# Batched recommender product: batch columns as TensorE's weights, embeddings with a column of ones as the moving operand

### Which function is being tuned?

```python
r_inputs: (1024, 12500)  uniform in [0, 1)
embeddings: (12500, 64)  normal

out = jnp.matmul(inputs, embeddings)
s = jnp.sum(inputs, axis=-1, keepdims=True)
out = jnp.where(s > 0, out / s, jnp.zeros_like(out))
```

### What does the change do?

The batch becomes the weights: each chunk is multiplied as 8 blocks of 128 batch columns, and the moving operand is the 64 embedding columns and a 65th of ones, so that column 64 of each product is the sum. Each block has a PSUM bank of its own, and the batch lies on the partitions of the result from the start. VectorE copies each tile's embeddings beside the ones and adds nothing. The chunk of 84 rows comes first, then 19 tiles of 4 chunks in a ring of 5 slots; the last 21 chunks have memory of their own and are loaded in three phases, by blocks of the batch: 4 blocks, then 2, then 2, each over all 21 chunks. After each phase its blocks are scaled, masked and stored. The ScalarE copies, the transposes and the StreamTranspose are gone.

```diff
-SIZES = [CHUNK_TILE] * BODY + [2] * 3 + [1] * 4
-SLOTS = 9
+BODY = 19
+SLOTS = 5
+GROUP = 21
+PHASES = [(4, [4, 4, 4, 3, 3, 3]), (2, [6, 6, 5, 4]), (2, [5, 4, 4, 3, 2, 2, 1])]
...
         @block.sync
...
+            sp.dma_start(head_x[0:FIRST_ROWS, :], source(head)).then_inc(head_landed, 16)
+            for n in range(BODY):
                 if n >= SLOTS:
                     sp.wait_ge(multiplied, n - SLOTS + 1)
-                    wait_added(sp, n - SLOTS)
...
+                sp.dma_start(ring[n % SLOTS][:], source(body[n])).then_inc(landed[n % SLOTS], 16)
+            for f in range(len(PHASES)):
+                for i, p in enumerate(phase[f]):
+                    at = piece_at(f, i)
+                    sp.dma_start(last_x[:, at:at + p[3]], source(p)).then_inc(phase_landed[f][i], 16)
+            for f in range(len(PHASES)):
+                js = blocks_of(f)
+                sp.wait_ge(result_ready, f + 1)
+                sp.dma_start(out[:, js.start * DIM:js.stop * DIM], result[:, js, :].rearrange("p j d -> p (j d)")
+                             ).then_inc(stored, 16)
...
         @block.tensor
...
-                for h in range(2):
-                    mm = nc.tensor.matmul(acc[DIM * h:DIM * (h + 1), :], slot(n)[0:k, c, BATCH:WIDTH],
-                                          slot(n)[0:k, c, HALF * h:HALF * (h + 1)],
-                                          start=n == 0 and c == 0, stop=n == LAST)
...
+            def multiply(f, x, e, first=False, last=False):
+                for j in range(PHASES[f][0]):
+                    mm = nc.tensor.matmul(product[:, FIRST_BLOCK[f] + j, 0:M], x[:, P * j:P * (j + 1)], e,
                                           start=first, stop=last)
                 return mm
...
+            for n in range(BODY):
+                pe.wait_ge(e_ready, n + 2)
+                for c in range(C):
+                    x = ring[n % SLOTS][:, c * BATCH:(c + 1) * BATCH]
+                    mm = multiply_all(x, ring_e[n % SLOTS][:, c, :])
                 mm.then_inc(multiplied, 1)
...
+            for f in range(len(PHASES)):
+                width = PHASES[f][0] * P
+                for i in range(len(phase[f])):
+                    pe.wait_ge(phase_landed[f][i], 16)
+                    for k in range(PHASES[f][1][i]):
+                        c = sum(PHASES[f][1][:i]) + k
+                        at = GROUP * DIM + GROUP * FIRST_BLOCK[f] * P + c * width
+                        mm = multiply(f, last_x[:, at:at + width], last_e[:, c, :], last=c == GROUP - 1)
+                mm.then_inc(product_ready[f], 1)
...
         @block.vector
...
+            for n in range(BODY):
+                dve.wait_ge(landed[n % SLOTS], 16 * (n // SLOTS + 1))
+                nc.vector.tensor_copy(ring_e[n % SLOTS][:, :, 0:DIM],
+                                      ring[n % SLOTS][:, C * BATCH:C * (BATCH + DIM)]
+                                      .rearrange("p (c d) -> p c d", d=DIM)).then_inc(e_ready, 1)
...
+            for f in range(len(PHASES)):
+                js, count = blocks_of(f), PHASES[f][0]
+                sums, products = product[:, js, DIM], product[:, js, 0:DIM]
+                dve.wait_ge(product_ready[f], 1)
+                nc.vector.reciprocal(inverse[:, js], sums).then_inc(scale_ready, 1)
+                nc.vector.tensor_scalar(positive[:, js], sums, 0.0, None, ALU.is_gt).then_inc(scale_ready, 1)
+                dve.wait_ge(scale_ready, 2 * f + 2)
+                nc.vector.tensor_tensor(scaled[:, js, :], products,
+                                        inverse[:, js].unsqueeze(2).broadcast_to((P, count, DIM)), ALU.mult
+                                        ).then_inc(scaled_ready, 1)
                 dve.wait_ge(scaled_ready, f + 1)
+                nc.vector.copy_predicated(result[:, js, :],
+                                          positive[:, js].unsqueeze(2).broadcast_to((P, count, DIM)),
+                                          scaled[:, js, :]).then_inc(result_ready, 1)
```

More of the change, by code:

```diff
@@ L5, with layout, add @@
 P = 128
-CHUNK_TILE = 4
-BODY = 22
-WIDE = 17
-SIZES = [CHUNK_TILE] * BODY + [2] * 3 + [1] * 4
-LAST_ROWS = 96
-SLOTS = 9
-ROWS_PADDED = P * (sum(SIZES) - 1) + LAST_ROWS
+BUCKETS = 12500
+BATCH = 1024
+DIM = 64
+BLOCKS = BATCH // P
+BANK = 512
+CHUNK_TILE = 4
+BODY = 19
+SLOTS = 5
+FIRST_ROWS = BUCKETS % P
+GROUP = 21
+PHASES = [(4, [4, 4, 4, 3, 3, 3]), (2, [6, 6, 5, 4]), (2, [5, 4, 4, 3, 2, 2, 1])]
+def layout():
+    parts, at = [], 0
+    def add(name, chunks, rows, width):
+        nonlocal at
+        parts.append((name, chunks, rows, width, at))
+        at += rows * width
+    add("head", 1, FIRST_ROWS, BATCH + DIM)
+    for _ in range(BODY):
+        add("body", CHUNK_TILE, P, CHUNK_TILE * (BATCH + DIM))
+    for f, (blocks, pieces) in enumerate(PHASES):
+        for i, c in enumerate(pieces):
+            add(f"phase{f}", c, P, c * blocks * P + (GROUP * DIM if f == 0 and i == 0 else 0))
+    return parts, at
 def rec_kernel(nc: bass.Bass, packed: bass.AP, out: bass.AP):
@@ L18, in rec_kernel @@
     ALU = mybir.AluOpType
[L19 to L28, removed]
-    C = CHUNK_TILE
[L30 to L33, removed]
+    M = DIM + 1
+    C = CHUNK_TILE
+    parts, _ = layout()
+    head = parts[0]
+    body = [p for p in parts if p[0] == "body"]
+    phase = [[p for p in parts if p[0] == f"phase{f}"] for f in range(len(PHASES))]
+    FIRST_BLOCK = [sum(b for b, _ in PHASES[:f]) for f in range(len(PHASES))]
     ctx = ExitStack()
@@ L80, in rec_kernel @@
         block = ctx.enter_context(nc.Block())
[L82 to L99, removed]
@@ L102, in wide_count, with piece_at @@
[L102 to L112, removed]
+        def piece_at(f, i):
+            if f == 0 and i == 0:
+                return 0
+            before = GROUP * FIRST_BLOCK[f] * P + sum(PHASES[f][1][:i]) * PHASES[f][0] * P
+            return GROUP * DIM + before
@@ L114, in _, with source, blocks_of @@
+        def source(p):
+            _, _, rows, width, at = p
+            return packed[at:at + rows * width].rearrange("(p w) -> p w", w=width)
+        def blocks_of(f):
+            return slice(FIRST_BLOCK[f], FIRST_BLOCK[f] + PHASES[f][0])
         @block.sync
         def _(sp):
-            for n in range(TILES):
+            sp.dma_start(head_x[0:FIRST_ROWS, :], source(head)).then_inc(head_landed, 16)
+            for n in range(BODY):
                 if n >= SLOTS:
                     sp.wait_ge(multiplied, n - SLOTS + 1)
-                    wait_added(sp, n - SLOTS)
[L120 to L127, removed]
+                sp.dma_start(ring[n % SLOTS][:], source(body[n])).then_inc(landed[n % SLOTS], 16)
[3 more added lines that the diff above has]
+                    sp.dma_start(last_x[:, at:at + p[3]], source(p)).then_inc(phase_landed[f][i], 16)
@@ L129, in _ @@
+            for f in range(len(PHASES)):
[3 more added lines that the diff above has]
+                             ).then_inc(stored, 16)
+            sp.wait_ge(stored, 16 * len(PHASES))
         @block.tensor
         def _(pe):
-            def multiply(n, c):
-                k = rows_of(n)
-                for h in range(2):
-                    mm = nc.tensor.matmul(acc[DIM * h:DIM * (h + 1), :], slot(n)[0:k, c, BATCH:WIDTH],
-                                          slot(n)[0:k, c, HALF * h:HALF * (h + 1)],
-                                          start=n == 0 and c == 0, stop=n == LAST)
-                return mm
@@ L144, in sum_rows @@
                                           start=first, stop=last)
                 return mm
[L147 to L154, removed]
-                mm.then_inc(multiplied, 1)
[L156 to L171, removed]
+            def multiply_all(x, e, first=False):
+                for f in range(len(PHASES)):
+                    js = blocks_of(f)
+                    mm = multiply(f, x[:, js.start * P:js.stop * P], e, first=first)
+                return mm
@@ new lines, in _ @@
+            pe.wait_ge(e_ready, 1)
+            multiply_all(head_x[0:FIRST_ROWS, 0:BATCH], head_e[0:FIRST_ROWS, 0, :], first=True)
+            for n in range(BODY):
[3 more added lines that the diff above has]
+                    mm = multiply_all(x, ring_e[n % SLOTS][:, c, :])
+                mm.then_inc(multiplied, 1)
+            pe.wait_ge(e_ready, BODY + 2)
+            for f in range(len(PHASES)):
[7 more added lines that the diff above has]
+                mm.then_inc(product_ready[f], 1)
@@ L173, in _ @@
         @block.vector
         def _(dve):
[L175 to L195, removed]
@@ L199, in _ @@
[L199 to L212, removed]
-                nc.vector.tensor_tensor(scaled[:, b, :], flip[f].rearrange("p (j d) -> p j d", d=DIM),
-                                        over_block(inverse, b), ALU.mult).then_inc(scaled_ready, 1)
-            dve.wait_ge(result_zeroed, 1)
-            for f, b in enumerate(parts):
-                dve.wait_ge(scaled_ready, f + 1)
```

(58 more changed lines are left out.)

40 lines of the change are left out of this document (16 added, 24 removed).

### Where does the old version spend its time?

How to read it: one execution, slowest core, us unless ns; L and a number is a source line. 1 busy time by engine, 2 the same in 40 slices (tenths; PEclk the granted TensorE clock), 3 DMA queues, 4 the chain that set the end, 5 groups by cost and what they waited for, 6 DMA issues and landing times.

```text
span 140.2 us, 1419 instructions
## 1 busy us (share of the span) xinstructions
PE 109.0 (78%) x628; PEld 31.9 (23%) x628; DVE 81.6 (58%) x44; ACT 1.9 (1%) x3; POOL 1.2 (1%) x8
## 2 busy tenths in 40 slices
PE   0019999979779878878878977977979977999880
PEld 0003222312212312312321321321323321232120
DVE  0000747746746846846845945945655955998633
ACT  3000000000000000000000000000000000000010
POOL 3000000000000000000000000000000000000000
PEclk9999999999999999999999999999999999999997
DMA  5999999999999999999999999999999999999302
GB/s 149 407 447 417 432 437 427 442 412 442 417 432 432 422 437 422 417 442 422 427 432 422 442 422 417 437 417 447 417 417 447 412 442 395 420 417 381 93 0 75
DMA packets 4438, 54.81 MB, mean 391 GB/s; under 512 B 496, under 2 KB 752, under 8 KB 1232
## 3 DMA queue, kind: packets, MB, share of 16 engines
q1 hardware_dynamic: 4288, 54.59, 92.7%
q10 hardware_dynamic: 144, 0.13, 0.3%
HBM read 54.45 MB, written 0.26 MB: 390 GB/s over the span
## 4 chain that ended last, share of the span: by engine, by line
DMA 85%; PE 8%; DVE 4%; issue 1%; SPq 0%; DVEq 0%
DMA ring<-in_packed_dram 85%; PE acc L134 6%; DVE wide_sum L182 2%; PE sum_ps L143 2%; DVE tail_sum L193 1%; PE flip L170 0%; DVE scaled L213 0%; DVE result L218 0%; SPq L121 0%; DVEq L36 0%; DVE positive L204 0%; DVEq L86 0%; SPq L110 0%
## 5 line engine op out<-in xcount | busy, mean ns | idle before, releaser
L134 PE MATMUL acc<-ring 128*64 128x512 f32 x392 | 92.7, 614 | 27.1 <-DMA ring<-in_packed_dram 27.1
L182 DVE TENSOR_TENSOR wide_sum<-wide_sum,ring 128x3072 f32<-128x3072 f32 x15 | 50.4, 3358 | 27.6 <-DMA ring<-in_packed_dram 27.6
L134 PEld LDWEIGHTS acc<-ring 128*64 128x64 f32 x392 | 26.6, 140 | 81.9 <-issue 54.0
L193 DVE TENSOR_TENSOR tail_sum<-tail_sum,ring 128x1024 f32<-128x1024 f32 x20 | 24.5, 1225 | 9.6 <-DMA ring<-in_packed_dram 8.9
L143 PE MATMUL sum_ps<-ring,ones 128*32 128x256 f32 (+1 forms) x200 | 16.0, 391 | 0.0
L182 DVE TENSOR_TENSOR wide_sum<-ring 128x3072 f32<-128x3072 f32 x1 | 3.4, 3358 | 15.0 <-DMA ring<-in_packed_dram 15.0
L143 PEld LDWEIGHTS sum_ps<-ring,ones 128*32 128x32 f32 (+1 forms) x200 | 3.9, 108 | 20.3 <-issue 20.3
L226 ACT COPY acc_sb<-acc 128x256 f32<-128x256 f32 x2 | 0.6, 376 | 133.2 <-PE acc L134 133.2
L193 DVE TENSOR_TENSOR tail_sum<-ring 128x1024 f32<-128x1024 f32 x1 | 1.2, 1226 | 1.8 <-DMA ring<-in_packed_dram 1.8
L200 DVE STREAM_TRANSPOSE turned<-sum_ps 128x256 f32<-128x256 f32 x1 | 0.5, 451 | 2.3 <-PE sum_ps L143 2.3
L143 PE MATMUL sum_ps<-wide_sum,ones 128*32 128x256 f32 x24 | 1.5, 379 | 0.0
(11 more groups left out here) (7 smaller groups left out, 0.8 us busy)
## 6 DMA issues: line engine op xcount, KB each, us to landing
ring<-in_packed_dram SPq DMA_DIRECT2D x22, 2176.0 KB, 42.1
ring<-in_packed_dram SPq DMA_DIRECT2D x3, 1088.0 KB, 37.3
ring<-in_packed_dram SPq DMA_DIRECT2D x3, 544.0 KB, 27.3
ring<-in_packed_dram SPq DMA_DIRECT2D x1, 408.0 KB, 19.8
out_dram<-result SPq DMA_DIRECT2D x1, 128.0 KB, 1.8
out_dram<-result ACTq DMA_DIRECT2D x1, 128.0 KB, 1.8
```

What stands on the lines that cost most here:

```text
L134: mm = nc.tensor.matmul(acc[DIM * h:DIM * (h + 1), :], slot(n)[0:k, c, BATCH:WIDTH], slot(n)[0:k, c, HALF * h:HALF * (h + 1)], start=n == ...
L182: nc.vector.tensor_tensor(wide_sum[:], before, slot(n)[:, 0:ADDED, 0:BATCH], ALU.add).then_inc(wide_added, 1)
L193: nc.vector.tensor_tensor(tail_sum[:], before, slot(n)[:, c, 0:BATCH], ALU.add).then_inc(tail_added, 1)
```

### What were the times without the change?

| what | value |
|---|---|
| time, median of 3 (lowest to highest) | 141.84 us (141.56 to 141.9) |
| the profiled execution: its time, its span | 141.97 us, 140.2 us |
| TensorE matmul busy | 109.0 us, 78% |
| TensorE weight load busy | 31.9 us, 23% |
| VectorE busy | 81.6 us, 58% |
| DMA | 54.81 MB, mean 391 GB/s |
| chain that ended last | DMA 85%, TensorE 8%, VectorE 4% |

### What happened to the run time?

The edit cost 143.8% of the run time.

The changed kernel takes 345.92 us (345.83 to 346.2, 4 runs) against 141.87 us (141.56 to 142.26, 4 runs): a ratio of 2.438, 95% interval 2.432 to 2.445. The prediction was 137.9 us.

What follows compares the result with a forecast made beforehand. The prediction took the DMA loads to stay the bound, with the gain at the end: 141.84 - 4.4 (shorter end) + 0.5 (pieces landing together, small loads) = 137.9 us, range 136.6 to 143.0.

Steps and rivals of the forecast that it cites:

- A load of 128 weight columns takes 0.06 to 0.07 us: TensorE's 16 pairs a chunk: the load, not 0.055 us of streaming, sets the pace; 1.1 us a chunk, below 1.30.
- DMA stays the bound, TensorE 85% busy: Steady stream: loads at 1.30 us a chunk still set the time, ending near 132.2 us; TensorE keeps up, some 85% busy.
- Load and matmul overlap: TensorE's pairs in each chunk: weight load and matmul run together, so 16 x 0.068 = 1.1 us a chunk.
- The rival in the prediction: TensorE's pairs: load and short matmul do not overlap; 0.09 to 0.115 us a pair, 156 us; chance of slower 0.21.
- The end becomes shorter by 4.4 us: After the last load lands: 3.6 us instead of 8.0, saving 4.4; 0.5 given back for pieces landing together and small loads.
- VectorE's sums were not last in the steady stretch: Steady stretch: VectorE's sums leave, but they were not last there; no size given.

Runs made afterwards that it cites:

- a kernel of like pairs: Against the changed kernel: product left out, two tiles loaded, then stages of 48 matmuls differing in one thing each; 128 weight, 65 moving columns first took 0.216 us a pair.

### Why was the prediction wrong?

**The main cause.** The change makes the 128x128 blocks of the batch TensorE's weights. In float32 a pair of weight load and matmul with 128 weight columns takes 0.112 us at the upper clock level (2.4 GHz), and the kernel never reached that level: its pairs took 0.2136 us from the first to the last, at 1.2 GHz. A chunk has 16 of them, 3.42 us, while the loads bring a chunk in 1.30 us. So TensorE sets the end, 1568 x 0.2136 = 335 us busy in a span of 344. Two runs divide the 204 us that the kernel lost. With every matmul moving its columns twice over, which lifted the clock and left the number and size of the loads as they were, it took 189.6 us: about 48 us over the kernel before are due to the weight loads at the upper level, and about 156 us to the clock. With 12 long matmuls put in front, 1216 pairs took 135.9 us in place of 259.7. It is not the rest of the change: with the operands' roles put back and the sums over buckets left out, but its loads and copies kept, the kernel took 139.3 us.

**"A load of 128 weight columns takes 0.06 to 0.07 us" failed first.** The prediction took this from the start-to-start distance of two loads ahead of the transposes, which together span 0.20 us. These were the first loads after a stretch of 0.45 us without one. The row of the next two, from the same trace of the kernel before (start us, us, what), gives another pace:

```profile
135.88 0.21 PEld L170 LDWEIGHTS flip<-ident,acc_sb 128*128 128x128 f32 x2
```

The first two start at 135.66 and the next two at 135.88, two loads in 0.22 us, 0.11 each: the short distance was a head start and not how many loads fit into a time. The four matmuls followed each other at 0.11 us too. The prediction put that down to streaming 128 columns and halved it for 65. In a kernel of like pairs, at the upper level, a pair with 128 weight columns took 0.112 us with 65 moving columns and 0.112 with 128: halving the streaming did nothing. Streaming 128 columns would take about 0.108 us by itself, an estimate from the pair of 512 moving columns, 0.431 us. The transposes had both 128 weight and 128 moving columns, so their interval fitted both causes, and the sum picked the one that halves. With 0.112 a chunk is 1.79 us, over the 1.30 of the loads, and the forecast would have been about 190 us, an estimate from 1568 pairs and some 14 us at the two ends. The Trainium skill, "TensorE: Matmul & The Clock Gate", section "LDWEIGHTS (loading the stationary operand)", gives a load, in ns, as its number of columns over 1.2, which makes 107 ns for 128 by estimate. The traces come near it at the upper level, with 0.112 us a pair, and differ by a factor of two at the lower one, with 0.2136.

**"DMA stays the bound, TensorE 85% busy" failed with it,** and the clock was not thought of at all. The kernel before runs at the upper level from 15.33 us on, by its clock record; its matmuls of 512 columns take 1.06 us each before that and 0.59 after it. The prediction took the level over. The changed kernel was counted busy for 97% of the span, and in its trace no record of the clock stands. Its views say 1.00 and mislead. With half of the weight columns the same kernel shows 38 matmuls at work in 2 us at 1.00, 22 where 0.50 is recorded, and 21 early on, where again 1.00 is given but no record has begun. That the changed kernel ran at the lower level rests on three things. Its pairs took 1.9 times as long as the same pairs in the run with 12 long matmuls in front. In a kernel of like pairs, with the DMA engines idle, that factor appears within one stage at 80.80 us, where a record of the upper level begins. And the kernel before and the four runs of the whole kernel that reached the fast rate have such a record too, beginning at 12.87 to 15.82 us, where their rate changes, while the two that stayed slow, the changed kernel and the one with 16 moving columns, have none. No run isolates which property of the matmuls lifts the level. The same page of the Trainium skill, section "What's actually happening", calls the lower level the default that activity must release; these traces agree, as all six kernels that record a rise run at the slow rate before it. The section "Seeing it yourself" of the same page of the Trainium skill warns that the recorded events are not reliable; no run here bears that out, as the rate changes where each record of a rise begins.

**"Load and matmul overlap" was right.** With 16 moving columns in place of 65 the kernel took 345.7 us, the same; streaming is wholly hidden behind the load. The rival in the prediction was that load and matmul do not overlap, which gave 156 us. It had the right side, from a wrong mechanism, and it was 190 us short of the outcome, most of it because it too stood on the upper clock.

**"The end becomes shorter by 4.4 us" was nearly right.** With the operands' roles put back and the change's loads, phases and stores kept (sums and transposes left out), the kernel took 139.3 us against 141.8 on the same chip. The work behind the last load shrank from 8.0 to 4.3 us, by 3.7 us where 4.4 were forecast, and the load itself landed 1.0 us later (133.2 us), where 0.5 had been allowed. So with TensorE out of the way the plan for the end was worth 2.5 us, by one run, and without the cost of the sums and transposes that this run left out.

**"VectorE's sums were not last in the steady stretch" was right.** With the operands' roles put back VectorE is busy for 10.1 us in place of 81.6, and the last load still landed no earlier, at 133.2 us against 132.2.

### What carries over to other kernels?

Before swapping the operands of a float32 matmul, count weight columns as carefully as moving ones: here 128 weight columns cost 0.112 us a pair at best, twice the pair of 64 weight columns and the same 65 moving ones (0.06), so the wide operand belonged on the moving side, where it took 139.3 us with the same loads. A price read from a handful of instructions after a pause can be a head start, as the 0.06 us was here; look for the distance between the matmuls themselves in a long stretch, and for a stretch in which only one of the candidate causes is large. And check the clock by the number of like instructions per microsecond, not by the level that a view prints, above all when the change makes each matmul shorter. A trace without any record of the clock has not measured it.

### What did the hardware show that was not expected?

- More work made the kernel faster: 130 moving columns per pair took 189.6 us, 65 took 345.9, and 16 took 345.7.
- The level has a memory. Pairs with 128 weight and 65 moving columns never lifted it in 335 us, but held it for 175 us once 12 long matmuls had lifted it. With 64 weight columns the kernel lifted it by itself at 15.8 us.
- The cost in weight columns has a step in its effect: 64 in place of 128 brought the changed kernel from 345.9 to 139.65 us, because the pair fell to 0.06 us and the clock rose as well.
- A view may say 1.00 for a start at the lower level: in the kernel before the matmuls of 512 columns took 1.06 us each up to 15 us and 0.59 us from 15.6 us on, both at a printed 1.00. The record of the upper level begins at 15.33 us.
- Pairs with 64 weight and 65 moving columns took 0.06 us each in one half of the array and 0.03 us when they went to its two halves in turn, both at the upper level.
- In bfloat16 the pair of 128 weight and 65 moving columns took 0.034 us, and there is one pair per matmul in place of two.
